# Negated maxima of heads 2 to 15 written into the stacked queries by DMA, with a longer lead

## What was changed

For heads 2 to 15 the fold is gone. GpSimd splits the negated maximum into a small tile `nmax_row` (128 partitions x 2 queries, bf16), and four DMAs a head, two issued by GpSimd and two by SP, write its two parts into the two spare rows of each half of `qst`. The scores read `qst` itself. So that a DMA moves 4 bytes from a partition, the 128 queries of a max item are now every second one. Heads 0 and 1 keep their folds and a lead of 6 items; from head 2 on the lead is 10, and in the steps of max items 14 to 17 there is a max item and nothing of the scores or products, only two warming matmuls.

```diff
-LEAD = PER_HEAD + 2
+LEAD, ROW_LEAD = PER_HEAD + 2, PER_HEAD + 6
+FIRST_ROW_HEAD = 2
...
-    for i in range(QUANTA + LEAD + 1):
-        q = i - LEAD
-        h, j = divmod(q, PER_HEAD)
+    for i in range(QUANTA + ROW_LEAD + 1):
         if i < MAX_ITEMS:
             order.append(("max", i))
+        q = i - LEAD if i - LEAD < FIRST_ROW_HEAD * PER_HEAD else i - ROW_LEAD
+        if i - LEAD >= FIRST_ROW_HEAD * PER_HEAD > q:
+            continue
...
-            if s % PER_HEAD == PER_HEAD - 1 and s < QUANTA - 1:
+            if s % PER_HEAD == PER_HEAD - 1 and s // PER_HEAD + 1 < FIRST_ROW_HEAD:
                 order.append(("fold", s // PER_HEAD + 1))
...
+        def row_write(h, half, k):
+            at = HALF_ROWS[half][0] + k
+            return qst[at:at + 1, h, :].bitcast(F32), nmax_row[:, h % 2, k, :].bitcast(F32)
...
+            def write_rows(h):                                    # on SP
+                sp.wait_ge(nmax_split, h + 1)
+                for k in range(MPARTS):
+                    sp.dma_start(*row_write(h, 1, k)).then_inc(rows_landed[1][h % 2], 16)
-            for h in range(PE_STACKED, H):
-                stack_k(sp, h, 1)
+            for h in range(PE_STACKED, H + 6):
+                if h < H:
+                    stack_k(sp, h, 1)
+                if h >= FIRST_ROW_HEAD + 6:
+                    write_rows(h - 6)
...
             def split_max(h):                                     # on GpSimd
                 pool.wait_ge(nmax_ready, h + 1)
-                if h >= 2:
-                    pool.wait_ge(ring_ready, RING_AT["fold", h - 2] + 1)
+                if h >= FIRST_ROW_HEAD:
...
+                    row = nmax_row[:, h % 2]
+                    pool.tensor_copy(row[:, 0, :], nmax[:, h % 2, :]).then_inc(nmax_high, 1)
+                    pool.wait_ge(nmax_high, h + 1)
+                    pool.tensor_tensor(row[:, 1, :], nmax[:, h % 2, :], row[:, 0, :], ALU.subtract).then_inc(nmax_split, 1)
+                    pool.wait_ge(nmax_split, h + 1)
+                    for k in range(MPARTS):
+                        pool.dma_start(*row_write(h, 0, k)).then_inc(rows_landed[0][h % 2], 16)
+                    return
...
-                if i == 4 or 6 <= i <= PER_HEAD + LEAD:
+                if i == 4 or 6 <= i <= PER_HEAD + LEAD or LEAD <= i - FIRST_ROW_HEAD * PER_HEAD < ROW_LEAD:
                     busy(WARM_MAX, max_banks(use)[:, 0:CHUNK])
...
-                                     qst[a:b, h, qt * P:(qt + 1) * P],
+                    own = slice(qt * P, (qt + 1) * P) if h < FIRST_ROW_HEAD else slice(qt, OWN, QT)
+                    last = pe.matmul(max_banks(use)[:, half * CHUNK:(half + 1) * CHUNK], qst[a:b, h, own],
...
+                if j == 0 and h >= FIRST_ROW_HEAD:                # scores(h, j)
+                    for half in range(HALVES):
+                        pe.wait_ge(rows_landed[half][h % 2], ((h - FIRST_ROW_HEAD) // 2 + 1) * MPARTS * 16)
...
-                                         kst[a:b, h, t * P:(t + 1) * P], qmx[a:b, h % 2, :], start=True, stop=True)
+                                         kst[a:b, h, t * P:(t + 1) * P],
+                                         qmx[a:b, h, :] if h < FIRST_ROW_HEAD else qst[a:b, h, :], start=True, stop=True)
```

More of the change, by code:

```diff
@@ L209, in build @@
         nmax_p = sb("nmax_p", [P, 2, QT, P], BF16)
+        nmax_row = sb("nmax_row", [P, 2, 2, QT], BF16)
         acc_sb = sb("acc_sb", [P, OWN])
@@ L288, in build @@
         sel_loaded = sem("sel_loaded")
+        rows_landed = [[sem(f"rows_landed_{side}_{n}") for n in range(2)] for side in "ab"]
         q_stacked = sem("q_stacked")
@@ L497, in split_max @@
                 pool.wait_ge(nmax_ready, h + 1)
-                if h >= 2:
-                    pool.wait_ge(ring_ready, RING_AT["fold", h - 2] + 1)
+                if h >= FIRST_ROW_HEAD:
+                    if h >= FIRST_ROW_HEAD + 2:
+                        for half in range(HALVES):
+                            pool.wait_ge(rows_landed[half][h % 2], (h - FIRST_ROW_HEAD) // 2 * MPARTS * 16)
+                    row = nmax_row[:, h % 2]
[6 more added lines that the diff above has]
+                    return
                 both = nmax_p[:, h % 2].rearrange("p q (s m) -> p q s m", s=HALVES)
@@ L536, in _ @@
                     mix_weight(h - 9)
-                if h % 2 == 1 and h >= 5:
-                    divide((h - 5) // 2)
+                if h % 2 == 0 and h >= 6:
+                    divide((h - 6) // 2)
+            divide(PAIRS - 3)
             divide(PAIRS - 2)
@@ L1028, in _ @@
                         one_less_ready, 1)
-                if (h, r) == (7, 0):
+                if (h, r) == (8, 2):
                     halo_own()
-                if (h, r) == (9, 0):
+                if (h, r) == (10, 2):
                     halo_divide()
@@ L1034, in _ @@
                     halo_stats(1)
-                for pair in range(PAIRS):
-                    if USE_AT["turn", pair] == USE_AT["max", i] + 1:
+                for pair in range(PAIRS - 1):
+                    if USE_AT["max", i] < USE_AT["turn", pair] < USE_AT.get(("max", i + 1), len(USES)):
                         take_turn(pair)
@@ L1424, in max_scores @@
                         pe.wait_ge(k_stacked[half][lane], (turn + 1) * len(RUNS) * 16)
-                if i == 4 or 6 <= i <= PER_HEAD + LEAD:
+                if i == 4 or 6 <= i <= PER_HEAD + LEAD or LEAD <= i - FIRST_ROW_HEAD * PER_HEAD < ROW_LEAD:
                     busy(WARM_MAX, max_banks(use)[:, 0:CHUNK])
                 for half, (a, b) in enumerate(HALF_ROWS):
-                    last = pe.matmul(max_banks(use)[:, half * CHUNK:(half + 1) * CHUNK],
-                                     qst[a:b, h, qt * P:(qt + 1) * P],
+                    own = slice(qt * P, (qt + 1) * P) if h < FIRST_ROW_HEAD else slice(qt, OWN, QT)
+                    last = pe.matmul(max_banks(use)[:, half * CHUNK:(half + 1) * CHUNK], qst[a:b, h, own],
                                      kst[a:b, h, n * CHUNK:(n + 1) * CHUNK], start=True, stop=True)
@@ L1458, in scores @@
                     take_slot(first + half)
-                if j == 0:
+                if j == 0 and h < FIRST_ROW_HEAD:
                     pe.wait_ge(ring_taken, RING_AT["fold", h] + 1)
+                if j == 0 and h >= FIRST_ROW_HEAD:
+                    for half in range(HALVES):
+                        pe.wait_ge(rows_landed[half][h % 2], ((h - FIRST_ROW_HEAD) // 2 + 1) * MPARTS * 16)
                 for k in range(KT_ITEM):
```

## What the kernel has to compute

```python
q, k = _rope(to_heads(ln(x) @ Wq + bq)), _rope(to_heads(ln(x) @ Wk + bk))
v = to_heads(ln(x) @ Wv + bv)
scores = jnp.einsum('bhic,bhjc->bhij', q, k) / np.sqrt(HD)      # 16 heads, 2048 x 2048
attn = softmax(scores)                                          # subtracts the maximum of each row
x = x + (attn @ v) @ Wp + bp
x = x + ffn(ln(x));  x = x + attn_b(ln(x));  x = x + ffn(ln(x)) # attn_b: over the heads of one position
```

## Where the time went without the edit

| | before |
|---|---|
| time, median of 3 runs (lowest to highest) | 168.58 us (167.51 to 169.59) |
| profiled execution: its time / span of its slowest core | 169.03 us / 167.2 us |
| PE / PEld busy | 154.1 us (92%) / 73.3 us (44%) |
| DVE busy | 128.5 us (77%) |
| ACT busy | 117.8 us (70%) |
| POOL busy | 67.9 us (41%) |
| ACT fold copies, line 743 | 16, mean 373 ns |
| ACT exponentials, line 752 | 128, mean 596 ns |

### One profiled run, no edit

The page is one execution under the profiler, slowest core; times in us unless marked ns, Lnnn a source line. Parts: engine busy times, 40 slices in busy tenths (PEclk is TensorE's granted clock), DMA queues, the critical chain, the costliest instruction groups (busy, mean ns, idle before and its releaser), DMA issues.

```text
span 167.2 us, 3670 instructions; the slowest of 8 cores (163.8 to 167.2 us)
## 1 busy us (share of the span) xinstructions
PE 154.1 (92%) x1347; PEld 73.3 (44%) x1347; DVE 128.5 (77%) x253; ACT 117.8 (70%) x243; POOL 67.9 (41%) x141
## 2 busy tenths in 40 slices
PE   7999899986999999999999999999797999999883
PEld 2456453422333334334333333332344656578652
DVE  1889889886599897998989989998004683979764
ACT  3596775469689798897998988989957652505252
POOL 8957679571505531563376351201000002556300
PEclk9999999999699999999999999999999985799999
DMA  5991025555434532211221020000000000000001
GB/s 121 198 290 37 0 75 136 76 57 63 71 52 70 75 49 26 24 15 13 24 28 16 8 28 2 2 4 0 4 0 0 4 0 0 0 0 0 4 0 33
DMA packets 5033, 6.70 MB, mean 40 GB/s; under 512 B 1930, under 2 KB 3100, under 8 KB 5012
## 3 DMA queue, kind: packets, MB, share of 16 engines
q1 hardware_dynamic: 3448, 5.09, 14.2%
q0 software_dynamic: 1568, 1.38, 7.8%
HBM read 3.38 MB, written 0.33 MB: 22 GB/s over the span
## 4 chain that ended last, share of the span: by engine, by line
PE 67%; ACT 10%; DVE 9%; issue 4%; POOL 4%; DMA 4%; SPq 2%; DVEq 0%; POOLq 0%
PE psum L1482 18%; PE psum L1428 11%; PE psum L1465 11%; ACT probs L752 5%; DMA x<-in_x 4%; PE psum L1646 3%; PE psum L1652 3%; PE psum L1539 2%; PE psum L1235 2%; PE psum L1447 2%; PE psum L1291 2%; PE psum L1317 2%; DVE mpart L990 1%; POOL k_parts L478 1%; POOL probs L474 1%
## 5 line engine op out<-in xcount | busy, mean ns | idle before, releaser
L990 DVE TENSOR_REDUCE mpart<-psum 128x1 f32<-128x1024 f32 x64 | 76.0, 1218 | 10.3 <-PE psum L1428 10.3
L752 ACT ACTIVATE probs<-psum 128x512 f32<-128x512 f32 x128 | 69.6, 596 | 9.3 <-PE psum L1465 6.8
L1482 PE MATMUL psum<-probs,v 128*32 128x256 f32 x512 | 40.4, 394 | 1.1 <-ACT acc_sb L760 1.1
L1465 PE MATMUL psum<-qmx,kst 50*128 50x256 bf16 x256 | 25.4, 274 | 3.0 <-ACT probs L752 1.8
L1428 PE MATMUL psum<-kst,qst 50*128 50x512 bf16 x128 | 25.2, 390 | 0.3
L392 POOL DMA_DIRECT2D kst<-k_parts x42 | 24.4, 590 | 0.3 <-POOL k_parts L478 0.3
L502 POOL CAST nmax_p<-nmax 128x4 bf16<-128x4 f32 x16 | 3.2, 201 | 51.6 <-DVE nmax L997 51.6
L1428 PEld LDWEIGHTS psum<-kst,qst 50*128 50x128 bf16 x128 | 6.2, 93 | 25.5 <-issue 21.5
L1482 PEld LDWEIGHTS psum<-probs,v 128*32 128x32 f32 x512 | 10.8, 108 | 14.4 <-issue 9.9
L1465 PEld LDWEIGHTS psum<-qmx,kst 50*128 50x128 bf16 x256 | 9.7, 94 | 12.7 <-ACT probs L752 8.0
L623 ACT ACT_TABLE_LOAD x8 | 10.3, 1283 | 0.8 <-PEq L1805 0.7
(11 more groups left out here) (210 smaller groups left out, 227.0 us busy)
## 6 DMA issues: line engine op xcount, KB each, us to landing
x<-in_x SPq DMA_DIRECT2D x4, 256.0 KB, 4.7
w_late<-in_w_late SPq DMA_DIRECT2D x1, 832.0 KB, 6.2
kst<-k_parts SPq DMA_DIRECT2D x14, 48.0 KB
kst<-k_parts POOLq DMA_DIRECT2D x14, 48.0 KB, 2.7
kst<-k_parts SPq DMA_DIRECT2D x14, 32.0 KB
kst<-k_parts POOLq DMA_DIRECT2D x14, 32.0 KB, 2.7
qst<-q_scratch SPq DMA_DIRECT2D x2, 168.0 KB
qst<-q_scratch SPq DMA_DIRECT2D x2, 112.0 KB
```

The costliest lines, as they stand in the source:

```text
L752: act.activation(probs[:, (h // 2) % 2, h % 2, KT_ITEM * g:KT_ITEM * (g + 1), :].rearrange("p t n -> p (t n)"), bank(n % SLOTS), ACT.Exp, ...
L990: dve.tensor_reduce(mpart[:, h % 2, qt, n:n + 1], max_banks(use), AX_X, ALU.max).then_inc(max_taken, 1)
L1465: last = pe.matmul(bank((first + half) % SLOTS)[:, k * OWN:(k + 1) * OWN], kst[a:b, h, t * P:(t + 1) * P], qmx[a:b, h % 2, :], start=True, ...
L1482: last = pe.matmul(acc_strips(pair)[STRIP * s:STRIP * (s + 1), :], v32[:, t, 2 * pair + e, :], probs[:, pair % 2, e, t, :], start=(it == 0 ...
```

## Timing with the edit

Faster: a run takes 0.68% less time than it did.

| | before | after |
|---|---|---|
| time, median of 20 runs each | 169.2 us | 167.72 us |
| ratio | | 0.9932, 95% interval 0.9911 to 0.9953 |
| span of the profiled execution's slowest core | 167.2 us | 165.4 us |
| core 6, join of head 2 to join of head 15 | 72.06 us | 66.82 us |
| core 6, join of head 15 to the start of the last copy of sums | 9.31 us | 13.70 us |

What follows compares the result with a forecast made beforehand. VectorE was taken as the loop's next limit once TensorE and ScalarE are relieved. The terms, -4.0 + 4.0 us, came to about nothing, shaded by half a microsecond for undercounted VectorE waits: 168.0 us, range 164.5 to 173.0 us.

Steps and rivals of the forecast that it cites:

- the last maximum coming earlier: Loop over the heads: without 14 folds the last maximum is joined 4.0 us earlier, at 112.3 instead of 116.3 us.
- the work behind it growing longer: Behind the last join: the longer lead makes the time to the last copy of sums 13.7 us instead of 9.7.
- VectorE was to be the next limit: Loop over the heads: VectorE limits once TensorE and ScalarE are relieved, so not all the folds' time is gained.
- the 4.0 that had been taken: VectorE's waits for max items, 6.1 us between 45 and 127 us: 4.0 us of them counted as gained.
- the 10.2 that had been added up for VectorE: VectorE's own work in two heads: eight reductions, two joins and one turn, about 10.2 us of 10.82.
- the four score items: Missing in steps of max items 14 to 17, they come back behind the last maximum: four times 1.13, 4.5 us.
- the last fold: Behind the last maximum: the last head's fold falls away, about 0.5 us off the 4.5 us.
- The row writes were to hide behind other work: Between a join and its head's first scores: writes take 4.4 us, reductions give 6.1 us, so they mostly hide.
- The feared other side: Row writes: 128 pieces of 4 bytes cost 6.8 us in all, 14 heads each stall 0.7 us, time 178 us.

## Review

### Why the prediction held

168.0 us was forecast and 167.72 us measured; a change of -0.6 us against the time then known was forecast, and the ratio of 0.9932 makes it about -1.2 us. The forecast was a difference of two terms, the last maximum coming earlier and the work behind it growing longer. Both were there, each a little larger than it was said. That the total came so close owes something to luck, as the two errors have opposite signs.

- VectorE was to be the next limit. Confirmed. With the folds gone VectorE runs its four reductions of a head without a gap (4.62 us), and its waits for TensorE between 45 and 127 us fall from 5.4 to 1.6 us on the same core.
- The last maximum was to come 4.0 us earlier. This is the mis-sized term: it came 5.1 us earlier (115.25 to 110.12 us on core 6). VectorE's waits gave 3.8 us, near the 4.0 that had been taken. What was left out is that reductions without a gap take less time each: the 51 of them from 45 to 127 us fill 60.4 us before and 59.3 us after. So two heads take 9.85 us, not the 10.2 that had been added up for VectorE: two rows of four reductions fill 9.24 us (1.155 us each), where their mean length of 1.218 us would make 9.74.
- The longer lead was to give 4.0 us back. It gave back 4.4 us: from the last join, where a head's partial maxima are put together, to the end of the last copy of sums 9.68 us before, 14.07 after, forecast 9.7 and 13.7. The forecast took 4.5 us for the four score items and 0.5 us off for the last fold; measured apart, the longer lead adds 4.97 us where there are no folds, and the missing fold takes 0.45 us off at the old lead. The four score items that are missing in the steps with a max item alone (one wait of ScalarE of 4.75 us) are done behind the last maximum, where ScalarE is busy for 9.0 of the 10 us from 110 to 120 us and VectorE for 0.9.
- The row writes were to hide behind other work. Confirmed at this lead: without them the kernel took 168.13 us, a ratio of 0.9930 against the 0.9932 with them, and no core of the changed kernel's profile lists a wait of TensorE for them. The feared other side, pieces of 4 bytes that are dearer to issue or to land than wide copies, did not show: 585 ns to issue and 2.0 us to land, against 578 ns and 2.7 us for a copy of 48 KB. The Trainium skill puts a fixed cost of about 2.0 us on a DMA that GpSimd issues ("DMA: Bandwidth & Descriptors", on the anatomy of one DMA); the trace agrees with 2.0 us for 0.5 KB.

The main cause of the small gain is that the two halves of the change nearly cancel, and this is shown by doing each alone. Folds taken away at the old lead of 6 items, with no maximum written or subtracted for heads 2 to 15: 162.97 us, 4.05% faster than before. The longer lead of 10 items with the folds kept: 173.19 us, 2.1% slower. Both together: 0.7% faster. The lead of 10 items costs the lead of 6 some 5 us once the folds are gone (162.97 against 168.13 us, both without row writes), and that is the price of the time given to the DMAs. On core 6 the two terms leave a gain of 0.7 us; what makes the rest of the measured 1.2 us is not shown.

How much of that price the DMAs need is only partly settled. With a lead of 8 the ratio to the kernel before was 1.0020, and 0.9894 with SP's row writes issued one key copy sooner. On most cores of both, one wait of TensorE for the first rows, at head 2, and the half clock behind it took back the shorter tail. On a core without that wait 78.67 us pass from the join of head 2 to the last copy of sums, against 80.52 with the lead of 10, so an estimate of what a lead of 8 with its first rows on time would gain is 1.9 us.

### What to carry to other kernels

Work taken off two engines that run level with a third gains only until the third is the limit; read that limit from its back-to-back spacing in the timeline, not from the mean length of an instruction. A longer lead between two stages moves items behind the end of the first stage, and there each costs the second stage's full time: price it as items times that pace before counting any gain. The first use after such a shift is the tight one, since the queue that must issue it may still be full of the stage before.

### What the runs showed of the hardware

- A DMA that gathers 4 bytes from each of 128 partitions into one row (512 bytes) lands no later here than a copy of wide rows: 1.9 us at least, 2.0 median, 3.6 at most over the 22 that GpSimd issued between 60 and 112 us, against a median of 2.7 us for 48 KB. The packets on the page rose from 5,033 to 9,963 while the two queues' share of the DMA engines' time hardly moved (14.2 to 14.4% and 7.8 to 8.1%).
- One pause of TensorE of 1.3 us, behind 3 us in which it was busy for 2.54, cost 3.3 us with the clock of 1.2 GHz that held for at least 5.5 us behind it. In the two kernels with a lead of 8 the clock fell there on all 14 cores that had the wait (1.1 to 2.3 us; granted 0.70 to 0.87 from 46 to 54 us) and stayed at 1.00 on the two that had none.
- The slowest core sets the time. In the profiled execution of the changed kernel all eight cores had a granted clock under 1.00 (0.978 to 0.990), on seven of them by falls behind the loop alone. In its 20 runs the 24 cores that kept 1.00 throughout, of 160, had spans of 162.6 to 164.0 us (median 162.9), and the slowest core of each run 165.3 to 166.7 us (median 165.9). These 3 us are more than the whole effect of the change.
